# Second expert stage: weighted rows scatter-added in DRAM in one chain, without a combine stage

## The edit

The sixteen router scores of every token are made (zero for experts that the token did not choose) and stored beside its normalized row, so that a gathered row has 272 values. In the expert stage ScalarE takes each block's column of scores out of the gathered rows and, once VectorE has added the bias, multiplies the block by it. x is stored to the output rows at the start of `logits_phase`, and the scatter adds the block onto the output rows in DRAM; since up to four blocks hold a row of one token, each scatter waits until the one before has landed. Unused rows of blocks go to 128 spare rows behind the output. `last_combine_phase` and `y1` are gone.

```diff
@@ logits_phase
+            if n == 1:
+                sp.dma_start(a["out"][0:TOKENS].rearrange("(t p) d -> p t d", p=P), m.x[:]).then_inc(x_stored, 16)
             for q in range(NCH):
                 sp.wait_ge(xn_ready, (q + 1) * CH)
                 sp.dma_start(xn_rows[:, q * CH:(q + 1) * CH], xn[:, q * CH:(q + 1) * CH]).then_inc(stored, 16)
             sp.wait_ge(stored, 16 * NCH)
+            if n == 1:
+                sp.wait_ge(x_stored, 16)
@@ routing_phase
+            if K > 1:
+                dve.wait_ge(hot_ready, 1)
+                did(dve.tensor_tensor(ex, ex, hots.rearrange("p e t -> p t e"), ALU.mult))
+                wait()
             did(dve.tensor_reduce(exs, ex, X_AXIS, ALU.add))
...
-                did(dve.tensor_tensor(m.pick_w[:, 0:K].rearrange("p k t -> p t k"), ex,
-                                      exs.unsqueeze(2).to_broadcast([P, T, K]), ALU.mult))
+                dve.tensor_tensor(ex, ex, exs.unsqueeze(2).to_broadcast([P, T, E]), ALU.mult).then_inc(scores_ready, 1)
...
+                sp.wait_ge(scores_ready, 1)
+                sp.dma_start(a["xn1"][:, D:D + E].rearrange("(t p) e -> p t e", p=P), ex).then_inc(scores_stored, 16)
...
+                sp.wait_ge(scores_stored, 16)
@@ gather_and_scatter
             pool.wait_ge(out_ready[i], d // bufs + 1)
-            pool.indirect_dma_start(a[f"y{n}"], bass.IndirectOffsetOnAxis(ap=m.dest[:, d:d + 1], axis=0),
-                                    out[:, i], None).then_inc(stored[i], 16)
+            at = bass.IndirectOffsetOnAxis(ap=m.dest[:, d:d + 1], axis=0)
+            if add:
+                if d >= 1:
+                    pool.wait_ge(stored[(d - 1) % bufs], 16 * ((d - 1) // bufs + 1))
+                ins = pool.indirect_dma_start(target, at, out[:, i], None, compute_op=ALU.add)
+            else:
+                ins = pool.indirect_dma_start(target, at, out[:, i], None)
+            ins.then_inc(stored[i], 16)
@@ experts1_phase, gpsimd
-            gather_and_scatter(m, pool, a, 1, xg, rows_in, taken, yo, out_ready, stored, NB, BUFS, 10)
+            gather_and_scatter(m, pool, a, 1, xg, rows_in, weight_taken, yo, out_ready, stored, NB, BUFS, 10, a["out"], add=True)
@@ experts1_phase, scalar
+            def take_weights(j, u):
+                for w, e in enumerate(experts(act, j * 2 + u)[0]):
+                    i = 2 * u + w
+                    act.copy(col(row_w, (j % 4) * WEIGHTS + i), col(xg[:, i], e + D)).then_inc(weight_taken[i], 1)
+
+            def weigh_out(j, u):
+                for i in (2 * u, 2 * u + 1):
+                    act.wait_ge(out_biased[i], j + 1)
+                    act.wait_ge(weight_taken[i], j + 1)
+                    act.activation(yo[:, i], yo[:, i], ACT.Copy, scale=col(row_w, (j % 4) * WEIGHTS + i)).then_inc(out_ready[i], 1)
...
             def step(j, u, last=False):
-                p = j * 2 + u
-                keep_hidden(p - 2, u)
+                keep_hidden(j - 1, u)
                 if not last:
-                    act.wait_ge(taken[2 * (1 - u) + 1], j + u + 1)
-                    act.copy(xt[:, 1 - u], x_turn[:, :].rearrange("p (w c n) -> p w c n", w=2, c=DC)).then_inc(xt_ready, 1)
-                sigmoid(p, u)
+                    keep_rows(j + u, 1 - u)
+                if not isinstance(j, int) or j + u >= 2:
+                    weigh_out(j - 2 + u, 1 - u)
+                if not last:
+                    take_weights(j + u, 1 - u)
+                sigmoid(j, u)
@@ second_experts
     experts1_phase(m, a)
-    last_combine_phase(m, a)
@@ constants and output
-    c["dest1"] = (token[:, None, :] * K1 + np.arange(K1)[None, :, None] + 1).reshape(P, -1)
+    c["dest1"] = np.tile(token + 1, (1, K1))
-    c["trash1"] = TOKENS * K1 + 1 + P * np.arange(NB1)[None, :] + i[:, None]
+    c["trash1"] = np.tile(TOKENS + 1 + i[:, None], (1, NB1))
-    a["out"] = nc.dram_tensor("out", (TOKENS, D), F32, kind="ExternalOutput").ap()
+    a["out"] = nc.dram_tensor("out", (TOKENS + P, D), F32, kind="ExternalOutput").ap()
```

More of the change, by code:

```diff
@@ L709, in logits_phase @@
     down = m.stage[:, 5120:5376].rearrange("p (i n) -> p i n", i=2)
-    xn_rows = a[f"xn{n}"].rearrange("(t p) d -> p t d", p=P)
+    xn_rows = a[f"xn{n}"][:, 0:D].rearrange("(t p) d -> p t d", p=P)
+    x_stored = sem(f"x_stored{n}")
     with nc.Block() as block:
@@ L845, in routing_phase @@
     top, top_at = m.top, m.top_at
+    owner = take(NB * E).rearrange("p (b e) -> p b e", b=NB)
     top_atf = take(8 * T).rearrange("p (t k) -> p t k", t=T)
-    wide = E if K == 1 else K
-    ex = take(wide * T).rearrange("p (t k) -> p t k", t=T)
+    ex = take(E * T).rearrange("p (t e) -> p t e", t=T)
+    scores_ready, scores_stored = m.sem(f"scores_ready{n}"), m.sem(f"scores_stored{n}")
     exs = take(T)
@@ L860, in routing_phase @@
     blk, row = take(K * T), take(K * T)
-    owner = take(NB * E).rearrange("p (b e) -> p b e", b=NB)
     ownf, ownc, digits = take(NB), take(NB), take(NB // 2 + 2)
@@ L874, in _ @@
             did, wait = steps.did, steps.wait
-            best = top[:, :, 0:1].to_broadcast([P, T, wide])
-            dve.tensor_tensor(ex, m.logits[:, :, 0:E] if K == 1 else top[:, :, 0:K], best, ALU.subtract).then_inc(shifted, 1)
+            best = top[:, :, 0:1].to_broadcast([P, T, E])
+            dve.tensor_tensor(ex, m.logits[:, :, 0:E], best, ALU.subtract).then_inc(shifted, 1)
             did(dve.tensor_copy(top_atf, top_at))
@@ L980, in _ @@
             did(dve.tensor_tensor(m.dest[:, 0:NB], gap, tb, ALU.add))
-            did(dve.tensor_single_scalar(m.source[:, 0:NB], srci, K.bit_length() - 1, ALU.arith_shift_right))
+            did(dve.tensor_copy(m.source[:, 0:NB], srci))
         @block.scalar
@@ L1037, in _, with gather_and_scatter @@
                 entry(rounds_of_entries - 1, u)
-def gather_and_scatter(m, pool, a, n, rows_in, rows_in_sem, rows_taken, out, out_ready, stored, nb, bufs, lag):
+def gather_and_scatter(m, pool, a, n, rows_in, rows_in_sem, rows_taken, out, out_ready, stored, nb, bufs, lag, target, add=False):
     for b in range(nb + lag):
@@ L1091, in _ @@
         def _(pool):
-            gather_and_scatter(m, pool, a, 0, xg, rows_in, [turned], yo, [y_ready], stored, NB, BUFS, 2)
+            gather_and_scatter(m, pool, a, 0, xg, rows_in, [turned], yo, [y_ready], stored, NB, BUFS, 2, a["y0"])
         @block.sync
@@ L1223, in _ @@
             steps.n = base + NB * 2
[L1226 to L1279, removed]
@@ L1760, in experts1_phase @@
     taken = [sem(f"e1_taken{i}") for i in range(BUFS)]
+    weight_taken = [sem(f"e1_weight_taken{i}") for i in range(BUFS)]
+    out_biased = [sem(f"e1_out_biased{i}") for i in range(BUFS)]
     out_ready = [sem(f"e1_out{i}") for i in range(BUFS)]
@@ L1769, in experts1_phase @@
     s = m.stage
[L1770 to L1773, removed]
+    gu_sb = s[:, 0:2048].rearrange("p (u w n) -> p u w n", u=2, w=2)
+    sig = s[:, 2048:3072].rearrange("p (u w n) -> p u w n", u=2, w=2)
+    xt = s[:, 3072:4096].rearrange("p (u w c n) -> p u w c n", u=2, w=2, c=DC)
+    xg = s[:, 4096:4096 + BUFS * ROW1].rearrange("p (i n) -> p i n", i=BUFS)
+    WEIGHTS = 4
+    row_w = s[:, 5312:5312 + 4 * WEIGHTS]
     ht = m.proj[:, 0:1024].rearrange("p (u w c n) -> p u w c n", u=2, w=2, c=DC)
@@ L1821, in keep_out @@
                     dve.tensor_tensor(yo[:, i], y_ps[u][:, w * D:(w + 1) * D], db[:, bass.ds(e[w] * D, D)],
-                                      ALU.add).then_inc(out_ready[i], 1)
+                                      ALU.add).then_inc(out_biased[i], 1)
             dve.wait_ge(m.w1_in, 16 * (2 * E1 + 2))
@@ L1870, in down @@
                 if not isinstance(j, int) or j >= 1:
-                    pe.wait_ge(out_ready[2 * u + 1], j)
+                    pe.wait_ge(out_biased[2 * u + 1], j)
                 for w, e in enumerate(experts):
@@ L1905, in _, with keep_rows @@
         def _(act):
-            def keep_rows(p, u):
-                act.wait_ge(taken[2 * u + 1], p // 2 + 1 if isinstance(p, int) else p)
+            def keep_rows(j, u):
+                act.wait_ge(taken[2 * u + 1], j + 1)
                 act.copy(xt[:, u], x_turn[:, :].rearrange("p (w c n) -> p w c n", w=2, c=DC)).then_inc(xt_ready, 1)
-            def sigmoid(p, u):
-                act.wait_ge(gate_ready, p + 1)
+            def take_weights(j, u):
+                for w, e in enumerate(experts(act, j * 2 + u)[0]):
+                    i = 2 * u + w
+                    act.copy(col(row_w, (j % 4) * WEIGHTS + i), col(xg[:, i], e + D)).then_inc(weight_taken[i], 1)
@@ L1912, in sigmoid, with keep_hidden @@
+            def weigh_out(j, u):
[3 more added lines that the diff above has]
+                    act.activation(yo[:, i], yo[:, i], ACT.Copy, scale=col(row_w, (j % 4) * WEIGHTS + i)).then_inc(out_ready[i], 1)
+            def sigmoid(j, u):
+                act.wait_ge(gate_ready, j * 2 + u + 1)
```

(32 more changed lines are left out.)

## The program it belongs to

```python
x = x + _L1_ffn_ref(_layernorm(x), ...)          # x: 2048 tokens x 256

def _L1_ffn_ref(hidden_states, router_weight, router_bias, gate_up_proj, gate_up_proj_bias,
                down_proj, down_proj_bias):      # 16 experts, 4 for each token, inner width 256
    logits = x @ router_weight.T + router_bias
    top_val, top_idx = jax.lax.top_k(logits, TOP_K)
    top_val = jax.nn.softmax(top_val, axis=-1)
    router_scores = jnp.zeros_like(logits).at[jnp.arange(T)[:, None], top_idx].set(top_val)
    gate_up = jnp.einsum('th,ehd->etd', x, gate_up_proj) + gate_up_proj_bias[:, None, :]
    gate, up = gate_up[..., ::2], gate_up[..., 1::2]
    gate = jnp.minimum(gate, LIMIT)
    up = jnp.clip(up, -LIMIT, LIMIT)
    glu = gate * jax.nn.sigmoid(gate * ALPHA)
    out = jnp.einsum('etd,edh->eth', (up + 1.0) * glu, down_proj) + down_proj_bias[:, None, :]
    out = out * router_scores.T[:, :, None]
    return out.sum(axis=0)
```

## Baseline

| what | us |
|---|---|
| median time (3 runs) | 935.82 (934.37 to 941.65) |
| profiled execution, its time | 936.3 |
| profiled execution, its span | 934.5 |
| busy PE / DVE / ACT / POOL | 783.0 / 535.0 / 319.5 / 301.7 |
| 650 to 880 us of the span: busy PE / DVE / ACT / POOL, of 230 us | 228.8 / 161.0 / 66.9 / 144.8 |
| 895 to 934.5 us: busy PE / DVE / ACT, of 39.5 us | 0 / 23.1 / 20.5 |
| granted TensorE clock, mean | 0.92 of full speed |

### One profiled run, no edit

How to read it: one execution, slowest core, us unless ns; L and a number is a source line. 1 busy time by engine, 2 the same in 40 slices (tenths; PEclk the granted TensorE clock), 3 DMA queues, 4 the chain that set the end, 5 groups by cost and what they waited for, 6 DMA issues and landing times. The chain is left out here.

```text
span 934.5 us, 13899 instructions
## 1 busy us (share of the span) xinstructions
PE 783.0 (84%) x3856; PEld 502.5 (54%) x3857; DVE 535.0 (57%) x1198; ACT 319.5 (34%) x632; POOL 301.7 (32%) x306
## 2 busy tenths in 40 slices
PE   7797756999999997887899997456999999999910
PEld 5575543666666665445456554254566666666610
DVE  3536861222222221587788885794766777766628
ACT  2124331222222222112567674253322222222217
POOL 0156301111111111036433331002566666666420
PEclk9798877999999999899899998777999999999965
DMA  8620166000000000202700000771222222222239
GB/s 259 256 105 1 58 213 186 23 22 22 22 22 22 22 22 18 90 1 91 270 1 0 0 0 1 233 307 34 74 84 90 84 85 89 84 90 86 66 132 351
DMA packets 46077, 84.53 MB, mean 90 GB/s; under 512 B 5664, under 2 KB 31136, under 8 KB 45792
## 3 DMA queue, kind: packets, MB, share of 16 engines
q1 hardware_dynamic: 36544, 58.21, 17.7%
q0 software_dynamic: 9504, 25.96, 9.0%
HBM read 64.89 MB, written 19.27 MB: 90 GB/s over the span
## 5 line engine op out<-in xcount | busy, mean ns | idle before, releaser
L1855 PE MATMUL psum<-weights,stage 128*128 x320 | 146.6, 601 | 2.0 <-ACT stage L1908 1.7
L1048 POOL DMA_INDIRECT stage<-xn,source x99 | 97.9, 988 | 137.9 <-issue 56.3
L1120 PE MATMUL psum<-weights,stage 128*128 x304 | 139.1, 601 | 0.6 <-ACT stage L1183 0.6
L1219 DVE TENSOR_TENSOR rows<-psum,rows 128x512 f32<-128x512 f32 x38 | 26.3, 692 | 171.4 <-ACT rows L1174 171.4
L1054 POOL DMA_INDIRECT y<-bias,dest x80 | 79.7, 997 | 64.7 <-DVE bias L1821 52.6
L1800 DVE TENSOR_TENSOR stage<-psum,rows 128x512 f32<-128x512 f32 x80 | 51.5, 686 | 75.2 <-PE psum L1855 75.2
L1855 PEld LDWEIGHTS psum<-weights,stage 128*128 128x128 f32 x320 | 58.6, 193 | 61.7 <-issue 61.7
L1120 PEld LDWEIGHTS psum<-weights,stage 128*128 128x128 f32 x304 | 55.8, 193 | 57.4 <-issue 57.4
L1876 PE MATMUL psum<-weights,proj 128*128 x320 | 75.9, 380 | 2.1 <-ACT proj L1916 2.1
L1054 POOL DMA_INDIRECT y<-stage,dest x19 | 18.8, 991 | 173.9 <-ACT stage L1188 173.9
L1139 PE MATMUL psum<-weights,rows 128*128 x304 | 72.1, 380 | 1.5 <-ACT rows L1178 1.5
(11 more groups left out here) (225 smaller groups left out, 1375.6 us busy)
## 6 DMA issues: line engine op xcount, KB each, us to landing
weights<-in_L_ffn_gate_up_proj SPq DMA_DIRECT2D x16, 512.0 KB, 10.0
rows<-y SPq DMA_DIRECT2D x12, 512.0 KB, 8.7
weights<-in_L_ffn_Wg SPq DMA_DIRECT2D x4, 1024.0 KB, 11.1
weights<-in_L_ffn_Wu SPq DMA_DIRECT2D x4, 1024.0 KB, 13.1
xn<-stage SPq DMA_DIRECT2D x8, 512.0 KB, 3.2
weights<-in_L_ffn_Wd SPq DMA_DIRECT2D x4, 1024.0 KB, 9.7
weights<-in_L_ffn_down_proj SPq DMA_DIRECT2D x16, 256.0 KB, 5.5
rows<-_L_ffn_gate_up_proj_bias SPq DMA_DIRECT2D x1, 4096.0 KB, 15.9
```

What stands on the lines that cost most here:

```text
L1048: pool.indirect_dma_start(rows_in[:, i], None, a[f"xn{n}"], bass.IndirectOffsetOnAxis(ap=m.source[:, b:b + 1], axis=0)).then_inc(rows_in_s ...
L1120: mm = pe.matmul(ps[:, :], xt[:, c], rhs, start=(c == 0), stop=(c == DC - 1))
L1219: steps.did(dve.tensor_tensor(prod[:, u], g_ps[u][:, :], sig[:, u], ALU.mult))
L1855: mm = pe.matmul(gu[u][:, w], xt[:, u, w, c], rhs, start=(c == 0), stop=(c == DC - 1))
```

## A guess before measuring

The prediction took the chain of adding scatters, each waiting for the previous landing, to bound the kernel instead of TensorE. 674 us plus 80 periods of 3.43 us gave 948 us, between 913 and 988 us.

## On the chip

The edit cost 12.5% of the run time.

The changed kernel takes 1054.4 us (1052.5 to 1060.1), the kernel before 937.9 us beside it. The ratio is 1.125, with a 95% interval of 1.118 to 1.132: slower by 12.5%. The profiled execution has a span of 1057.6 us and took 1060.1 us.

The account below looks back on a forecast made before the run.

Parts of the forecast that it names:

- the chain of waiting scatters: Second expert stage: each adding scatter waits for the previous landing, setting 3.43 us per block instead of TensorE's 3.02 us.
- the period: Second expert stage: time per block between adding scatters, 3.03 us plus a guessed 0.4 us, 3.43 us; break-even 3.27 us.
- dropping the combine stage: After the last scatter: about 37 us of loading, weighing, adding and storing were to be taken away.
- the second stream: In each adding scatter: DRAM write after a gather-like read; with more descriptors and the adding, a guessed 0.4 us.
- The other terms: Outside the repeated blocks: first scatter near 669.7 us, 2 us ahead, 1 us at the end, 1.3 us span to median.
- The front: Ahead of the expert stage: store of x, narrow scores and wider reduction, allowed 2 us.
- ScalarE's new work should not bind: Expert stage: four small ScalarE operations per pair of blocks fit beside its idle time, only sending scatters off later.
- the later first scatter: Start of the expert stage's scatters: ScalarE's added operations move the first from 665.27 us to near 669.7 us.
- The other side: Expert stage: adding scatter lands in under 3 us, TensorE still sets 3.02 us, 916 us; faster by over 1%: chance 0.34.
- a much slower transfer: Expert stage: slow case for the adding scatter, 3.9 us per block, giving 986 us.

## Afterwards

### Why the prediction was wrong

The prediction said that the chain of waiting scatters would take over from TensorE, and gave 948 us from 674 us + 80 periods of 3.43 us, with a range of 913 to 988 us. The time is 1054 us. The mechanism was right and the direction too; one term of the sum, the period, was far too small.

- **Main cause of the outcome.** Each of the 80 adding scatters waits until the one before has landed, so that one whole trip, 3.9 us to the landing and 0.79 us to the next start, stands in every block. A block costs 4.75 us where TensorE needed 3.02 before. From the first to the last scatter it is 375 us and not 231, 144 us more, and dropping the combine stage gives back only about 31 us behind the last one.
- **It takes both the adding and the wait.** With plain scatters and no wait the kernel took 917.0 us; with adding alone 940.7 us, with the wait alone 941.2 us, with both 1054.4 us. Alone each costs about 24 us; together 137 us, 89 us more than the two taken singly. Each alone just passes TensorE's pace, at 3.32 us per block: with the wait alone a plain trip and the time to the next start take 3.18 us; with adding alone GpSimd's issuing takes about 3.3 us, and a circle through a gather's trip and ScalarE takes as long. Only together does the longer trip stand in every block.
- **The step that failed: the period.** It was put together as 3.03 us, a gather's trip up to the matmul that it released, plus 0.4 us for the second stream, the descriptors and the adding. Both parts were too small. The adding scatter takes 3.9 us from issue to landing, 1.5 us more than a plain one: its transfer begins 0.5 us later, in step with an instruction on GpSimd that is 0.6 us longer, and runs 0.75 us longer; the rest is not resolved. And the 0.79 us from a landing to the next start of an indirect DMA on GpSimd was left out: the gather's row shows TensorE being released, 0.1 us after that gather's landing at 2.9 us, and that was carried over to GpSimd. With both, 3.9 + 0.8 = 4.7 us. The period was short by 1.32 us, which in 80 blocks is 106 us, the whole miss.
- **The other terms.** Put into the prediction's own sum, the measured period gives 674 + 80 x 4.75 = 1054 us. That it fits so closely is partly luck: the period comes from the profiled execution, which took 1060.1 us. In it the first scatter started at 675.2 us (671.7 predicted, with the 2 us ahead), and 7.2 us followed behind the start of the last one, where the sum has a period and 1 us. The other terms are right to within some 6 us.
- **The front.** 2 us were allowed for storing x, the scores and the wider reduction. From the start of the rstd computation to the first gather it is 60.6 us against 59.4: 1.2 us.
- **ScalarE's new work should not bind.** Nearly so. In the kernel with neither wait nor adding TensorE is busy for 188.3 of 190 us, but from the first gather to the last scatter the stage takes 10.1 us longer than before, and with adding alone ScalarE's weighing is on the chain. The prediction had only the later first scatter, 4.4 us, which is measured as 4.5.
- **The other side.** It was said that a fast trip would leave TensorE in command and give 916 us. The kernel without wait and adding takes 917.0 us, but two errors cancel in this: the prediction took 80 blocks of 3.02 us behind the first scatter, 242 us, where it is 237 us up to the last one, and 1 us at the end, where it is 7.4. And even a plain trip with the wait costs 3.18 us, so the condition could not have been met: with 0.77 us from landing to start, a trip of at most 2.25 us would have been needed, and the plain scatter already took 2.4.
- **The range.** Its upper end allowed for a period of 3.9 us, "a much slower transfer". The trip came out at just this 3.9 us; the 0.79 us to the next start stood on top of it and carried the time out of the range. The page "DMA: Bandwidth & Descriptors" of the Trainium skill, section "Anatomy of one DMA — SWDGE (gpsimd) path", fits a DMA from GpSimd as 2.0 us plus its bytes / 436,000. For 128 rows of 1 KB that is an estimate of 2.3 us, and the plain scatter's 2.4 us agrees; a gather's 2.8 us lies half a microsecond above it, and the adding scatter's 3.9 us far above it.
- **Could the wait be dropped?** The same page, section "Rules for kernel authors", says that an accumulate reads its destination and writes it later with nothing held in between, so that one must wait for the earlier DMA's semaphore. No run here let two scatters add to the same rows at once. What was shown is that two chains onto two copies take the exposure away: 946.7 us in a single execution, with the adding together of the copies left out, and that is still slower than the kernel before (933.7 us beside it).

### What to carry to other kernels

A wait on the previous DMA turns its whole trip into the cost of a step. Price it as issue to landing plus landing to next start on the same engine, both read from rows of that engine where there are any, and compare with the step's present pace before counting what else the change saves. Where a transfer is of a kind that no row shows, leave the range wide enough for it to be over half as long again (3.9 us for 2.4 here). If the chain is needed for correctness, two of them onto separate targets hid most of it here, in a kernel that left out the adding together of the targets. And compare a stage from its first instruction to its last: a busy TensorE hid 10 us of a slower stage.

### What the runs showed of the hardware

- An indirect scatter that adds in DRAM (128 rows of 1 KB, float32) lands 3.8 to 3.9 us after its issue (medians; 3.6 to 4.4 in the changed kernel), a plain one after 2.4. GpSimd is busy with its instruction for 1.55 to 2.1 us, in the median 1.59, and not 1.0, also with rows of 512 B. Its packets run for 1.25 us and not 0.5; with rows of 512 B for about 0.8 us, landing after 3.4.
- The adding scatter moves its 0.13 MB in 128 packets of about 1 KB and 16 small ones, the plain one in 32 of about 4 KB and 16 small ones.
- From the landing of an indirect DMA to the start of the next one that waits for it, GpSimd lets 0.75 to 0.80 us pass with adding (four times in the changed kernel 1.1 to 2.1 us) and 0.76 to 0.78 with plain scatters.
- Without a wait, adding scatters onto separate rows follow each other on GpSimd every 1.85 us (934.50 and 936.35 us), well under their landing time of 3.8 us: they overlap.
